# Edge sums of a graph network: one-hots made four at a time, waits shared by four tiles, and pairs of tiles added together

## The diff under test

The one-hots of four tiles are made by one instruction over 512 columns, with the row of numbers 0 to 127 read from PSUM; where edges have weights, a second instruction over 512 columns multiplies them in. In the two plain sums, "sage1" and "sage2" (no attention, no job), two tiles go into the two banks of a PSUM slot: the second tile lands in the first bank if it is of the same block, otherwise in the second, and one add takes both banks to two neighbouring blocks of `acc`. Multiplications by zeros open and close the banks. With a job, `psM` has two slots of one tile where it had four; in attention it keeps four. The semaphores become one for each ring slot; sorting steps wait once for four tiles. VectorE's order in a group changes: the scores and one-hots of later groups come ahead of the adds of this one, and `z` has two buffers. The indices of the group three ahead now wait for the adds of the group before, not for its products. The group of zeros that ran ahead of each loop, and the adds behind the loop, are gone.

```diff
-                psM = pb("psM", [P, EG, 512])
+                pairs = AD is None and job is None
+                R, UG = (2, EG // 2) if pairs else (2, EG) if job is not None else (4, EG)
+                nul = sb("nul", [1, 512], F16) if pairs else None
+                psM = pb("psM", [P, R, 2, 512] if pairs else [P, R, 512])
+                psI = pb("psI", [P, 512])
+                iota_ps = psI[:, 0:P]
+                if WT is not None:
+                    psW = pb("psW", [P, 512])
...
                         with act.Fori(0, trips) as i:
                             for g in range(GB):
+                                act.wait_ge(added[R - 1], turns(i, g * UG - 1) + 1)
                                 take_ids(i, g + AHEAD)
...
+                        def sum_pair(i, g, q, r):
+
+                            m = (g * UG + q) % R
+                            pe.wait_ge(added[m], turns(i, g * UG + q))
+                            nc.tensor.matmul(psM[:, m, 1, 0:W], nul[:, 0:P], nul[:, 0:W], start=True, stop=False)
+                            nc.tensor.matmul(psM[:, m, 0, 0:W], S[:, g, 2 * q, :], G[:, g, 2 * q, :], start=True, stop=False)
+                            nc.tensor.matmul(psM[:, m, bass.ds(r, 1), 0:W].rearrange("p a d -> p (a d)"), S[:, g, 2 * q + 1, :],
+                                             G[:, g, 2 * q + 1, :], start=False, stop=False)
+                            nc.tensor.matmul(psM[:, m, 0, 0:W], nul[:, 0:P], nul[:, 0:W], start=False, stop=True)
+                            nc.tensor.matmul(psM[:, m, 1, 0:W], nul[:, 0:P], nul[:, 0:W], start=False, stop=True).then_inc(summed[m], 1)
...
-                                for j in range(EG):
-                                    pe.wait_ge(added, i * U + (g * EG + j + 1 + EG))
-                                    nc.tensor.matmul(psM[:, j, 0:W], S[:, g, j, :], G[:, g, j, :], start=True, stop=True).then_inc(summed, 1)
+                                for q in range(2):
+                                    if pairs:
+                                        sum_pair(i, g, q, rl[g * 2 + q])
+                                    else:
+                                        sum_tile(i, g, 2 * q)
+                                        sum_tile(i, g, 2 * q + 1)
                                     if job is not None:
-                                        carry(i * U + (g * EG + j), g % 2 * EG + j)
+                                        r = g % 2
+                                        if q == 0:
+                                            pe.wait_ge(placed_t[r], i * 2 + (g // 2 + 1))
+                                            pe.wait_ge(scaled[r], i * 2 + (g // 2 + 1))
+                                        for j in range(2):
+                                            m = carry(r, q * 2 + j)
+                                if job is not None:
+                                    m.then_inc(moved[g % 2], 1)
...
-                        def make_s(i, k0, j):
-                            t = slice(k0 * EG + j, k0 * EG + j + 1) if i is None else bass.ds(i * U + (k0 * EG + j), 1)
-                            if WT is None:
-                                m = nc.vector.tensor_scalar(S[:, k0 % GB, j, :], iota_row[:, :], DL[:, t], None, ALU.is_equal)
-                            else:
-                                m = nc.vector.tensor_scalar(S[:, k0 % GB, j, :], iota_row[:, :], DL[:, t], WT[:, t], ALU.is_equal, ALU.mult)
-                            if j == EG - 1:
-                                m.then_inc(s_ready, 1)
+                        def make_s(i, k0):
+                            g = k0 % GB
+                            t = slice(k0 * EG, k0 * EG + EG) if i is None else bass.ds(i * U + k0 * EG, EG)
+                            lanes = iota_ps.unsqueeze(1).to_broadcast([P, EG, P])
+                            m = nc.vector.tensor_tensor(S[:, g, :, :], lanes, DL[:, t].unsqueeze(2).to_broadcast([P, EG, P]), ALU.is_equal)
+                            if WT is not None:
+                                m.then_inc(s_eq, 1)
+                                dve.wait_ge(s_eq, k0 + 1 if i is None else i * GB + (k0 + 1))
+                                m = nc.vector.tensor_tensor(S[:, g, :, :], S[:, g, :, :],
+                                                            psW[:, t].unsqueeze(2).to_broadcast([P, EG, P]), ALU.mult)
+                            m.then_inc(s_ready[g], 1)
+                        def place(i, k0):
+                            r = k0 % 2
+                            n = k0 * EG if i is None else i * U + k0 * EG
+                            pos = slot_of[job.e.name]["pos"][:, job.cols(n, EG)]
+                            nc.vector.tensor_tensor(Pp[:, r, :, :], iota_ps.unsqueeze(1).to_broadcast([P, EG, P]),
+                                                    pos.unsqueeze(2).to_broadcast([P, EG, P]), ALU.is_equal).then_inc(placed_p[r], 1)
+                            for j in range(EG):
+                                m = nc.vector.tensor_scalar(Ot[:, r, j, :], iota16[:, 0:job.e.tiles], job.tile(n + j), None, ALU.is_equal)
+                            m.then_inc(placed_t[r], 1)
...
+                        def add_up(i, g, x, b):
+                            u = g * UG + x
+                            dve.wait_ge(summed[u % R], turns(i, u))
+                            dve.wait_ge(added[(u - 1) % R], turns(i, u - 1) + 1)
+                            if pairs:
+                                to, ps = acc[:, bass.ds(b, 2), 0:W], psM[:, u % R, :, 0:W]
                             else:
+                                to, ps = acc[:, bass.ds(b, 1), 0:W].rearrange("p a d -> p (a d)"), psM[:, u % R, 0:W]
+                            nc.vector.tensor_tensor(to, to, ps, ALU.add).then_inc(added[u % R], 1)
...
                             for g in range(GB):
                                 if AD is not None:
                                     if not on_act:
+                                        weigh_here(i, g)
-                                    for j in range(EG):
-                                        add_up(i, g * EG + j, bl[g * EG + j])
                                     score(i, g + 1)
-                                    for j in range(EG):
-                                        make_s(i, g + AHEAD, j)
-                                else:
-                                    for j in range(EG):
-                                        add_up(i, g * EG + j, bl[g * EG + j])
-                                        make_s(i, g + AHEAD, j)
-                                        if job is not None:
-                                            dve.wait_ge(moved, i * U + (g * EG + j + 1))
-                                            place(i * U + (g * EG + EG + j), (g + 1) % 2 * EG + j)
+                                make_s(i, g + AHEAD)
+                                if job is not None:
+                                    dve.wait_ge(moved[(g + 1) % 2], i * 2 + ((g + 1) // 2 + 1))
+                                    place(i, g + 1)
+                                for x in range(UG):
+                                    add_up(i, g, x, bl[g * UG + x])
```

More of the change, by code:

```diff
@@ L127, in program @@
         blk = {e.name: sb(f"blk_{e.name}", [1, e.tiles + 3 * EG], I32) for e in (LA, LB, LF)}
+        first, rel = ({e.name: sb(f"{n}_{e.name}", [1, e.tiles // 2], I32) for e in (LA, LB, LF)} for n in ("first", "rel"))
         W1TAB = D + 1
@@ L257, in tile_blocks @@
                 link(nc.vector.tensor_scalar(blk[e.name][0:1, EG + a0:EG + a1], row[0:1, h, 0:a1 - a0], float(NT - 1), None, ALU.min))
+            pairs = blk[e.name][0:1, EG:EG + e.tiles].rearrange("p (t two) -> p t two", two=2)
+            link(nc.vector.tensor_copy(first[e.name][:, :], pairs[:, :, 0]))
+            link(nc.vector.tensor_tensor(rel[e.name][:, :], pairs[:, :, 1], pairs[:, :, 0], ALU.subtract))
         def halves_of(e):
@@ L765, in weigh_rows, with pieces @@
                                     m = nc.scalar.activation(part, part, ACT.Copy, scale=G[:, g, j, HEADS * c + h:HEADS * c + h + 1])
[L766 to L775, removed]
+                            m.then_inc(weighed[g], 1)
+                        def pieces(i, k0):
+                            r = k0 % 2
+                            act.wait_ge(placed_p[r], k0 // 2 + 1 if i is None else i * 2 + (k0 // 2 + 1))
+                            for j in range(EG):
+                                n = k0 * EG + j if i is None else i * U + (k0 * EG + j)
+                                for k in range(2):
+                                    m = nc.scalar.activation(Pk[:, r, j, k, :], Pp[:, r, j, :], ACT.Copy, scale=job.piece(k, n))
+                            m.then_inc(scaled[r], 1)
                         for k in range(AHEAD):
@@ L868, in _ @@
                         with pe.Fori(0, trips) as i:
+                            if pairs:
```

(14 more changed lines are left out.)

188 lines of the change are left out of this document (97 added, 91 removed).

## The computation

```python
# layer 0: weighted sum                     (edge sum "spmm")
x = x + segment_sum(edge_weight[:, None] * ln(x)[dst], src, 3125)
# layer 1: attention with 4 heads, twice    ("gat1", "gat2")
alpha = leaky_relu(a_src[src] + a_dst[dst]); e = exp(alpha - m[dst])
out = segment_sum(w[:, :, None] * h[src], dst, n)     # w = e / denom[dst]
# layer 2: weighted, normed                 ("gcn"); then attention over 16 values ("gatf")
msgs = xw[col] * norm[:, None]; h7 = segment_sum(msgs, row, N) + b
# layer 3: mean of the neighbours, twice    ("sage1", "sage2")
summed = segment_sum(x[src], dst, 3125); mean_nb = summed / maximum(deg, 1.0)[:, None]
```

## Where the time went without the edit

| | before |
|---|---|
| time, median of 3 | 8941.76 us |
| profiled execution: its time, its span | 8926.36 us, 8924.3 us |
| PE busy | 5299.1 us (59%) |
| DVE busy | 3748.9 us (42%), 12892 instructions |
| ACT busy | 2591.3 us (29%) |
| POOL busy | 3491.5 us (39%) |
| `psM` matmuls, L882 | 6080 records, 2223.5 us busy, 1308.0 us idle before |
| adds to `acc`, L913 | 3068, 1153.9 us busy, 1795.4 us idle before, most of it "issue" |
| gathers, L807 | 3052, mean 947 to 972 ns each |

### One profiled run, no edit

One profiled execution on the slowest core, in us unless ns is written; L12 is line 12 of the kernel. 1 busy time (PEld: TensorE's weight loads), 2 busy tenths in 40 slices (PEclk: granted clock), 3 DMA queues, 4 the chain that ended last, 5 costly groups with the idle time before them and its releaser, 6 DMA issues. The chain is left out here.

```text
span 8924.3 us, 111418 instructions
## 1 busy us (share of the span) xinstructions
PE 5299.1 (59%) x21740; PEld 3965.1 (44%) x21741; DVE 3748.9 (42%) x12892; ACT 2591.3 (29%) x8834; POOL 3491.5 (39%) x3625
## 2 busy tenths in 40 slices
PE   4956646657765775253675466663735545554596
PEld 2534334445544564242454366663523333223475
DVE  7966653244453445124666233332234433343101
ACT  2934421136653665011443111111200000001121
POOL 2035523225542553413554055552136624661202
PEclk8977868866666666586887655556966666666798
DMA  1022214412222222142222000012523312330444
GB/s 64 0 67 78 81 38 140 150 53 78 76 60 58 77 79 54 50 140 67 80 79 64 3 7 6 6 6 90 159 65 85 88 38 76 85 85 16 145 165 146
DMA packets 377269, 648.01 MB, mean 73 GB/s; under 512 B 75576, under 2 KB 258402, under 8 KB 375778
## 3 DMA queue, kind: packets, MB, share of 16 engines
q0 software_dynamic: 161120, 388.92, 17.0%
q1 hardware_dynamic: 216066, 258.17, 8.9%
HBM read 555.40 MB, written 91.42 MB: 72 GB/s over the span
## 5 line engine op out<-in xcount | busy, mean ns | idle before, releaser
L882 PE MATMUL psM<-G,S 128*128 128x257 f32 (+3 forms) x6080 | 2223.5, 501 | 1308.0 <-DVE acc L913 641.6
L882 PEld LDWEIGHTS psM<-G,S 128*128 128x128 f32 x6080 | 1426.4, 274 | 1889.6 <-DVE acc L913 902.0
L913 DVE TENSOR_TENSOR acc<-acc,psM 128x257 f32 (+3 forms) x3068 | 1153.9, 376 | 1795.4 <-issue 673.0
L807 POOL DMA_INDIRECT G<-table_ones,ids x1248 | 1194.3, 957 | 1442.0 <-ACT ids L754 1080.7
L807 POOL DMA_INDIRECT G<-table_gat,ids x840 | 798.3, 950 | 661.4 <-ACT ids L754 387.1
L765 ACT ACTIVATE G<-G 128x64 f32<-128x64 f32 x3360 | 825.1, 333 | 13.2 <-issue 3.3
L834 PE MATMUL psE<-AD,St 128*128 x2800 | 538.4, 320 | 394.5 <-ACT St L758 266.0
L834 PEld LDWEIGHTS psE<-AD,St 128*128 128x128 f32 x2800 | 550.4, 285 | 456.0 <-issue 435.2
L1396 POOL DMA_INDIRECT got<-out_by_expert,SL x200 | 192.9, 965 | 1297.4 <-PEq L1389 1237.7
L807 POOL DMA_INDIRECT G<-table_ffn_gat,ids x548 | 518.8, 947 | 385.2 <-ACT ids L754 227.8
L1304 PE MATMUL psY<-w2s,Ht 128*128 128x256 f32 x2240 | 521.9, 388 | 141.8 <-remote 96.0
(11 more groups left out here) (311 smaller groups left out, 6822.1 us busy)
## 6 DMA issues: line engine op xcount, KB each, us to landing
xs<-rows_by_expert SPq DMA_DIRECT2D x128, 256.0 KB, 5.3
w1s<-in_L_ffn_W SPq DMA_DIRECT2D x32, 1024.0 KB, 7.3
w2s<-in_L_ffn_W SPq DMA_DIRECT2D x32, 1024.0 KB, 5.7
out_by_expert<-ys SPq DMA_DIRECT2D x124, 256.0 KB
w1s<-in_L_ffn_W SPq DMA_DIRECT2D x60, 512.0 KB, 5.0
w2s<-in_L_ffn_W SPq DMA_DIRECT2D x60, 512.0 KB, 4.4
G<-table_ones,ids POOLq DMA_INDIRECT x1248
G<-table_gat,ids POOLq DMA_INDIRECT x840
```

Source lines behind the costliest of these rows:

```text
L807: pool.indirect_dma_start(G[:, g, j, :], None, table, bass.IndirectOffsetOnAxis(ids[:, g, j:j + 1], 0)).then_inc(gathered[g], 16)
L882: nc.tensor.matmul(psM[:, j, 0:W], S[:, g, j, :], G[:, g, j, :], start=True, stop=True).then_inc(summed, 1)
L913: nc.vector.tensor_tensor(ab, ab, psM[:, n0 % EG, 0:W], ALU.add).then_inc(added, 1)
```

## A guess before measuring

The prediction took the gathers as the edge sums' floor, with VectorE's late instructions and attention's chain holding sums above it. Gains of 208, 225, 100 and 152 us, together about 685 us, gave 8260 us, range 7980 to 8600.

## Measured

Run time stayed within half a per cent, up by 0.28%.

After the change the kernel takes 8957.24 us (median of 32 runs), beside 8935.42 us for the kernel before in as many runs. The ratio is 1.0028, with a 95% interval from 1.002 to 1.0037, so the change costs about 0.3%. (One of the 32 runs after lies far off, at 11457.54 us; the ratio leaves disturbed runs out.) The profiled execution after takes 8938.98 us, with a span of 8937.2 us.

The account below looks back on a forecast made before the run.

Parts of the forecast that it names:

- Step 1: In the seven edge sums, gathers are the floor at 1.25 us a tile; all seven there would give some 1100 us.
- Step 2: In wide attention, putting the next scores ahead of the adds breaks a chain: 1.69 to 1.42 us a tile, 225 us.
- Step 3: In the plain sums, fewer VectorE instructions relieve standstills that look like late instructions: 1.55 to 1.30 us a tile, 208 us.
- its way to a slower kernel: TensorE's longer plain loop and two slots in weighted sums lose 0.2 us on 1664 tiles, attention gains little: about 9140 us.
- Step 4: In the weighted sums, 1.65 to 1.53 us a tile over 832 tiles, 100 us, despite two slots instead of four.
- Step 5: In narrow attention, 1.63 to 1.35 us a tile over 544 tiles, 152 us.

## Looking back

### Why the forecast of a gain of 685 us was wrong

**What was forecast, and what came.** The forecast was 8260 us, by four gains: plain sums, wide attention, weighted sums and narrow attention were to come close to the pace of the gathers. The kernel went from 8935.42 to 8957.24 us (ratio 1.0028, 1.002 to 1.0037). Each step below is one of that forecast.

**The main cause.** Both kernels run their seven edge sums at the pace at which GpSimd's gathers get through with their pauses, 1.54 to 1.77 us a tile, and the change does nothing for that pace. Shown: with two of four gathers replaced by plain loads of as many rows, the kernel before fell from 8973.65 to 7151.71 us, and its sums to 0.90 to 1.24 us a tile, with VectorE's work as it was. So that work, which the change cuts, did not hold the sums. (Some slow instructions of VectorE went away there too; the change removed the same ones, and the time did not fall.) GpSimd is busy nearly the same before and after (399 and 398 us in the first wide attention, 395 and 394 in the second plain sum). The gathers go in bursts with pauses behind them, and in a sum the pauses, less the 0.30 us that lie between any two gathers, come to 151 to 209 us before and 172 to 207 us after in weighted and attention sums, and to 106 to 123 us in the plain ones. The change moved the pauses about more than it shortened them: in the first wide attention 77 pauses of 2.73 us on average before, 55 of 3.46 us after, with the 0.30. Where a sum got longer, its pauses did: by 19 of 21 us and by 40 of 43 in the two weighted sums.

**Step 1: the gathers are a floor of 1.25 us a tile, and what a sum takes above it is the engines' doing. The floor was right, the rest was not.** 0.94 us and a gap of 0.30 stand in both traces. But 1.25 is the pace inside a burst, and I took it for a pace that better engine code reaches. All seven sums at that pace would take 3800 us, 1249 less than measured; the forecast had some 1100, where the paces that it read from windows of 150 us give 1155. With half the gathers the engines of the wide attention need 1.24 us a tile, at a granted clock of 0.85 where it had been 0.68; that is just the gathers' 1.25, and yet together the two take 1.75. Half a microsecond a tile is lost in handing over. What happens in a pause is in the trace: several engines that had been finished for 1 to 3 us resume at the same moment, when the last gather of the burst has landed. In one case after the change, four transposes of TensorE end at 2210.33, the copy that waits for them starts at 2211.76, and VectorE and TensorE had started again 0.07 us before it. Of the finish signals of TensorE and ScalarE that can be matched to their instruction, 9 to 31% came over 0.5 us late in the sums before and 15 to 40% after, and none of 610 in the last experts' layer, beside whose products no gathers are issued. With a pause behind every four gathers, until they had landed, they fell to 0 to 1%, so the late signals go with long runs of gathers. That kernel took 9657.58 us all the same, since its pauses cost about 2.5 us each. The Trainium skill, page "DMA: Bandwidth & Descriptors", section "Anatomy of one DMA — SWDGE (gpsimd) path", gives a transfer issued by GpSimd a fixed cost of about 2.0 us, most of it the confirmation that the data has landed. The trace has 2.66 us of idle behind such a wait, somewhat more.

**Step 2: in the wide attention a chain closes in every group, from scaling to products, adds and only then the next scores. Wrong, and the largest term of the forecast (225 us).** The order of the text of the old loop was read as the order of the data; the rows that the step named show scaling, an add and two copies, and neither products nor scores. A group of zeros ahead of the loop had put each group's adds one trip later, so the scores waited for no product of their own group. The trace before shows them 1.22 us ahead of those products (2200.62 against 2201.84), and with half the gathers the old loop scaled group after group 4.64 us apart, which is ScalarE's own work. The change dropped the group of zeros and put the scores ahead of the adds, which comes to the same: wide attention 727 and 723 us before, 711 and 719 after, where other executions of the same code took up to 719 and 724. With the adds ahead of the scores and without the group of zeros, the chain does close: 9.24 us a group, 967 us a sum, 9529.03 us for the kernel. So the new order is needed, only not as an improvement.

**Step 3: in the plain sums late instructions of VectorE set the pace (208 us). The late instructions were real and went away; the time did not.** In the two plain sums 292 and 313 instructions of VectorE's sequencer took over 0.5 us instead of 40 to 57 ns, 212 and 226 us in all, and one in each does after the change. The sums went from 644 and 655 to 642 and 643 us. The standstills that I had laid on VectorE remained (one of 7.20 us on VectorE, with TensorE idle for 5.09 and GpSimd for 5.26 us, overlapping it); VectorE and TensorE came back 2.6 and 3.4 us after the last gather instruction of a burst. And TensorE, three products by zeros longer for a pair, now needs 2.77 us a pair, 1.38 us a tile, at a granted clock of 0.50 (1.2 GHz), where it had run at a mean of 0.65. With half the gathers the change made the plain sums slower for that, 1.41 against 0.90 us a tile; with all of them it is hidden but for 37 to 59 us in both sums together, which taking the zeros out gave back. The forecast expected little of this longer loop, and gave it weight only in its way to a slower kernel.

The Trainium skill, page "SBUF — State Buffer", section "Who interferes with whom", says that VectorE and GpSimd share a pair of ports that one instruction locks whole, that VectorE's operation with a scalar (the kind of the old one-hots) can take that pair when its operands meet certain conditions, and that its operation on two tensors with at most one of them in SBUF (the new ones, read from PSUM) does not. The end of the 700 ns instructions in the plain sums agrees with that, but they are sequencer instructions, of which the section does not speak, and no run changed the one-hots alone. Nor are the one-hots the whole of it: with the old ones and half the gathers the slow instructions fell to 74 and 69 in the plain sums and from 250 to 0 in the first weighted one, and with the new ones but four slots of `psM` the first weighted sum had 70 of them, where it had 9 with two slots. The same section says that TensorE and ScalarE wait for no one; what comes late here is their signals, of which it does not speak.

**Step 4: the weighted sums gain 100 us, and two slots instead of four cost little. Wrong in sign.** They lost 63.5 us (21 and 43). With four slots in the first weighted sum it took the 700 us of before, so there the two slots are the whole loss. In the second, moving the adds ahead of one-hots and placing made it 159 us longer, but without the old lag of one group, so that this says nothing of the old order; that the slots are to blame there too is by likeness only. The way named as the strongest to a slower kernel had the right parts, TensorE's longer plain loop and the two slots, and was far off in size: 9140 us.

**Step 5: narrow attention, 152 us forecast, 8 measured (907 to 899).** Other executions of the same code after the change took up to 906 us, so the 8 are not clear. With half the gathers it took 575 us in both kernels, 1.06 us a tile, with TensorE busy 573 and 572 of them at a granted clock of 0.50: the change makes its engines neither faster nor slower by a microsecond, and with all the gathers it is the gathers that hold it.

**What is left of the sum.** Weighted +63.5, plain −14.5, attention −28.9 us: +20 us in the two profiled executions, and 22 by the medians (8957.24 − 8935.42). Behind it the two kernels are far apart: with the gathers halved, the kernel after takes 7910.84 us and the one before 7151.71. The gathers hid 759 us of longer engine work as they hid VectorE's savings.

**What stays open.** Why the finish signals of other engines wait while GpSimd issues gathers back to back is not shown, nor how much of the pauses is their doing. Shown is that they are late in seven sums of two kernels and nearly cease to be where the runs are broken up. Four slots brought the first weighted sum from 721 to 700 us while 27% of its signals were late, beside 15% with two slots, so the share of late signals alone does not tell a sum's time. Whether the pauses are due to them or to the ring of four groups, which is filled again only when products (before) or adds (after) of an earlier group are done, was not separated by a run.

### What to carry to other kernels

Before pricing a saving on an engine, ask what a stage takes when its suspected limiter is cut in half: one run with half the gathers would have put 1822 us on the gathers, before anything was priced for VectorE. Read a loop's chain from the trace by matching the iteration that a wait counts to, since a null group ahead of a loop shifts one step by a whole group and the text does not show it. And where a stage is held by something else, work moved from one idle engine to another looks free, until the limiter is mended: here 759 us were waiting behind it.

### What the runs showed of the hardware

- Finish signals of TensorE and ScalarE came over 0.5 us late in 9 to 40% of the cases that can be told, in sums beside gathers in long runs; in none of 610 where GpSimd issued nothing, and in 0 to 1% with a wait behind every four gathers. In the case shown four of them came together, 1.4 to 3.0 us late, as the last gathers landed.
- A gather of 128 rows takes GpSimd 0.94 to 0.95 us and 1.25 us from start to start, the same for the wide attention's rows and for the narrow one's, although the stages move 77 and 6 GB/s.
- Waiting for four gathers to land before the next four costs about 2.5 us a time (2.66 in the row shown), and makes every kind of sum take the same 1.85 to 1.94 us a tile.
- Instructions of VectorE's sequencer that take 40 to 57 ns took about 700 ns some 300 times in a plain sum, one did after the change, and 74 and 69 with the old one-hots and half the gathers.
- Three short products by zeros in every pair kept TensorE busy 582 of 644 us at a granted clock of 0.50; without them it was busy 317 us at a mean of 0.65.
